# Root of the row norms in a layered attention kernel: Newton step as a product and a sum over values laid side by side

**Profile.** One profiled execution on the slowest core, in us unless ns is written; L12 is line 12 of the kernel. 1 busy time (PEld: TensorE's weight loads), 2 busy tenths in 40 slices (PEclk: granted clock), 3 DMA queues, 4 the chain that ended last, 5 costly groups with the idle time before them and its releaser, 6 DMA issues. The chain is left out here.

```text
span 429.9 us, 10808 instructions; the slowest of 8 cores (426.6 to 429.9 us)
## 1 busy us (share of the span) xinstructions
PE 372.8 (87%) x3915; PEld 262.7 (61%) x3915; DVE 308.0 (72%) x685; ACT 312.1 (73%) x580; POOL 236.0 (55%) x189
## 2 busy tenths in 40 slices
PE   4957665899999999999999999999999999998574
PEld 2425332575767667576766757676675767667463
DVE  2773759678778787877878787787878778783602
ACT  2654114498797979879897988979798797976532
POOL 7440106576666577466675746865586666545110
PEclk9966559799999999999999999999999999998966
DMA  8920003045316353063440447413544321303000
GB/s 183 336 89 2 0 2 98 0 109 117 81 50 188 95 135 87 8 176 115 119 131 8 112 143 120 144 37 85 163 105 122 80 51 50 90 11 95 7 2 6
DMA packets 16756, 38.16 MB, mean 89 GB/s; under 512 B 3264, under 2 KB 4928, under 8 KB 15936
## 3 DMA queue, kind: packets, MB, share of 16 engines
q1 hardware_dynamic: 16704, 37.47, 32.9%
HBM read 19.17 MB, written 0.20 MB: 45 GB/s over the span
## 5 line engine op out<-in xcount | busy, mean ns | idle before, releaser
L754 POOL TENSOR_TENSOR ts<-u 128x1024 f32<-128x1024 f32 x36 | 84.9, 2360 | 63.9 <-DVE u L924 63.5
L1023 PE MATMUL pH<-w,xT 128*128 128x512 f32 x144 | 76.8, 622 | 2.4 <-ACT xT L805 2.4
L759 POOL TENSOR_TENSOR ts<-ts,rs 128x1024 f32<-128x1024 f32 x36 | 67.8, 1904 | 10.9 <-DVE rs L914 10.9
L921 DVE TENSOR_TENSOR u<-pH,tab 128x512 f32<-128x512 f32 x72 | 49.6, 688 | 27.5 <-ACT sq L812 26.9
L765 POOL TENSOR_TENSOR pr<-pr,den 128x512 f32<-128x512 f32 x36 | 36.9, 1044 | 55.8 <-DVE den L949 55.8
L812 ACT ACTIVATE sq<-pH 128x512 f32<-128x512 f32 x72 | 42.4, 592 | 9.5 <-PE pH L1023 9.1
L924 DVE TENSOR_TENSOR u<-pH,tab 128x512 f32<-128x512 f32 x72 | 49.0, 680 | 0.0
L1032 PE MATMUL pT<-consts,ts 128*128 128x128 f32 x288 | 43.2, 286 | 4.9 <-POOL ts L759 4.9
L1069 PEld LDWEIGHTS pT<-pBD,vp 128*64 128x64 f32 x1152 | 37.8, 146 | 13.3 <-ACT pBD L861 13.3
L795 ACT ACT_TABLE_LOAD x35 | 44.9, 1283 | 0.6
L841 ACT ACTIVATE qBD<-pT 64x512 f32<-64x512 f32 x72 | 42.6, 592 | 3.6 <-PE pT L1032 2.7
(11 more groups left out here) (153 smaller groups left out, 630.7 us busy)
## 6 DMA issues: line engine op xcount, KB each, us to landing
vp<-vb SPq DMA_DIRECT2D x108, 128.0 KB, 2.4
w<-in_Wqkv SPq DMA_DIRECT2D x6, 1536.0 KB, 8.3
vp<-vb SPq DMA_DIRECT2D x60, 64.0 KB, 2.0
ffn<-in_ffn SPq DMA_DIRECT2D x6, 537.0 KB, 8.4
wo<-in_Wo SPq DMA_DIRECT2D x6, 512.0 KB, 7.2
rows<-in_rows SPq DMA_DIRECT2D x6, 192.0 KB, 6.5
att<-in_att SPq DMA_DIRECT2D x1, 384.0 KB, 5.8
consts<-in_consts SPq DMA_DIRECT2D x1, 384.0 KB, 10.3
```

What stands on the lines that cost most here:

```text
L754: nc.gpsimd.tensor_tensor(ts[:, i], u1[:, i], u2[:, i], ALU.add).then_inc(added[i], 1)
L759: nc.gpsimd.tensor_tensor(part, part, bcast(rs[:, i * H:(i + 1) * H], DH), ALU.mult)\
L921: nc.vector.tensor_tensor(u1[:, j, cols].rearrange("p (h d) -> p h d", d=DH), bank[:].rearrange("p (h d) -> p h d", d=DH), over_heads(tab[ ...
L1023: nc.tensor.matmul(ring.bank(kind, m, i)[:], xT[:, l % 2, t * P:(t + 1) * P], w[:, l % 2, c * HALF:(c + 1) * HALF], start=True, stop=True) ...
```

**Old kernel.**

| what | before |
|---|---|
| time, median of 3 runs | 432.2 us (431.21 to 433.56) |
| time of the profiled execution | 431.67 us |
| its span, slowest core | 429.9 us |
| TensorE busy | 372.8 us (87%) |
| ScalarE busy | 312.1 us (73%) |
| VectorE busy | 308.0 us (72%) |
| GpSimd busy | 236.0 us (55%) |

**Computes.**

```python
def l2norm(t):
    return t / jnp.maximum(jnp.linalg.norm(t, axis=-1, keepdims=True), 1e-12)

def attn_layer(x, Wqkv, qs, ksc, Wo):
    qkv = x @ Wqkv
    q, k, v = jnp.split(qkv, 3, -1)            # then split in 16 heads of 64
    q = l2norm(q) * qs
    k = l2norm(k) * ksc
    q = q * cos * scale + rotate_half(q) * sin * scale
    inv = 1.0 / scale
    k = k * cos * inv + rotate_half(k) * sin * inv
    out = local_attention(q, k, v)             # windows of 32, each looks one window back
    return out @ Wo

for i in range(6):
    x = attn_layer(shift_tokens(x), ...) + x
    x = ffn_layer(shift_tokens(x), ...) + x
```

**Change tried.** ScalarE's Exp now writes the root twice, into two neighbouring columns of a tile z of 5 values per sum, and a ScalarE copy writes the root times -65536/3 into a third. The floored sum lies in the fourth. VectorE multiplies the four in one row reduction (giving -(1/3) * 65536 * sum * r0^3) and adds r0 in a second row reduction. The factor 1.5 of the Newton step is in the constant rotary tables, computed on the host. The first VectorE step waits for the copy, and the copy waits for Exp.

```diff
--- before.py
+++ after.py
@@ -47,6 +47,7 @@
 NORM_FLOOR2 = 1e-24
 UNITS = DEPTH * OWN
 ROOT_GAIN = 256.0
+ROOT_K = -ROOT_GAIN * ROOT_GAIN / 3.0
 EXP_SET, GELU_SET = "natural_log_exp_and_others", "gelu_and_others"
 
 
@@ -663,7 +664,9 @@
             return ctx.enter_context(nc.psum_tensor(name, [P, HALF], F32))
 
         sq = sb("sq", [P, 2, INNER])
-        ss, sf, ln, r0, nt, rs = (sb(n, [P, 2 * H]) for n in ("ss", "sf", "ln", "r0", "nt", "rs"))
+        ss, ln, rs = (sb(n, [P, 2 * H]) for n in ("ss", "ln", "rs"))
+
+        z = sb("z", [P, 2 * H, 5])
         u1, u2, ts = (sb(n, [P, 2, INNER]) for n in ("u1", "u2", "ts"))
         vb = sb("vb", [P, 2, 2, HALF])
         mx = sb("mx", [P, 2, 8])
@@ -684,8 +687,8 @@
 
         tab_ready = sems["tab_ready"]
         sq_ready, norm_done = sig("sq_ready", 4), sig("norm_done", 2)
-        floored, ln_done, rooted, newton_a, newton_b, rs_ready = (sig(n) for n in (
-            "floored", "ln_done", "rooted", "newton_a", "newton_b", "rs_ready"))
+        floored, ln_done, exp_root, rooted, newton_a, rs_ready = (sig(n) for n in (
+            "floored", "ln_done", "exp_root", "rooted", "newton_a", "rs_ready"))
         added, scaled = sig("rope_added", 2), sig("rope_scaled", 2)
         v_moved = [sem(f"v_moved{t}") for t in range(OWN)]
         max_done, exp_done = sig("max_done", 2), sig("exp_done", 2)
@@ -815,10 +818,12 @@
 
                     use(EXP_SET)
                     floored.wait(act, m)
-                    nc.scalar.activation(ln[:], sf[:], ACT.Ln, scale=ROOT_GAIN * ROOT_GAIN).then_inc(ln_done[0], 1)
+                    nc.scalar.activation(ln[:], z[:, :, 4], ACT.Ln, scale=ROOT_GAIN * ROOT_GAIN).then_inc(ln_done[0], 1)
                     ln_done.wait(act, m)
                     rs_ready.wait(act, m - 1)
-                    nc.scalar.activation(r0[:], ln[:], ACT.Exp, scale=-0.5).then_inc(rooted[0], 1)
+                    nc.scalar.activation(z[:, :, 1:3], bcast(ln[:], 2), ACT.Exp, scale=-0.5).then_inc(exp_root[0], 1)
+                    exp_root.wait(act, m)
+                    nc.scalar.activation(z[:, :, 3], z[:, :, 1], ACT.Copy, scale=ROOT_K).then_inc(rooted[0], 1)
                 elif kind == "v":
                     tr.filled(act, kind, m, i)
                     if m >= 2:
@@ -900,18 +905,15 @@
                     norm_done.wait(dve, m, 0)
                     norm_done.wait(dve, m, 1)
                     rooted.wait(dve, m - 1)
-                    nc.vector.scalar_tensor_tensor(sf[:], ss[:], NORM_FLOOR2, ss[:], ALU.max, ALU.max).then_inc(floored[0], 1)
+                    nc.vector.scalar_tensor_tensor(z[:, :, 4], ss[:], NORM_FLOOR2, ss[:], ALU.max, ALU.max).then_inc(floored[0], 1)
                 elif kind == "newton":
 
                     rooted.wait(dve, m)
-                    nc.vector.scalar_tensor_tensor(nt[:], sf[:], -0.5 * ROOT_GAIN * ROOT_GAIN, r0[:], ALU.mult, ALU.mult)\
-                        .then_inc(newton_a[0], 1)
+                    nc.vector.tensor_reduce(z[:, :, 0], z[:, :, 1:5], AX.X, ALU.mult).then_inc(newton_a[0], 1)
                     newton_a.wait(dve, m)
-                    nc.vector.tensor_tensor(nt[:], nt[:], r0[:], ALU.mult).then_inc(newton_b[0], 1)
-                    newton_b.wait(dve, m)
                     for j in range(2):
                         scaled.wait(dve, m - 1, j)
-                    nc.vector.scalar_tensor_tensor(rs[:], nt[:], 1.5, r0[:], ALU.add, ALU.mult).then_inc(rs_ready[0], 1)
+                    nc.vector.tensor_reduce(rs[:], z[:, :, 0:2], AX.X, ALU.add).then_inc(rs_ready[0], 1)
                 elif kind == "rotate":
                     j, hh = divmod(i, 2)
                     sq_ready.wait(dve, m, i)
@@ -1153,7 +1155,7 @@
     power = ((pos - L // 2) / (WIN // 2)).astype(f)
     scale = np.power(base[None, :], power[:, None], dtype=f)
     cos, sin = np.cos(ang).astype(f), np.sin(ang).astype(f)
-    scale, unscale = scale * f(ROOT_GAIN), f(ROOT_GAIN) / scale
+    scale, unscale = scale * f(1.5 * ROOT_GAIN), f(1.5 * ROOT_GAIN) / scale
     rot = np.empty((4, OWN * P, DH), f)
     for i, (s, m) in enumerate(((scale, QK_SCALE), (unscale, 1.0))):
         rot[2 * i] = np.concatenate([cos * s, cos * s], -1) * f(m)
```

**After the run.** The edit cost 1.0% of the run time.

| | before | after |
|---|---|---|
| median time | 432.2 us | 436.94 us |
| ratio | | 1.010, 95% interval 1.0062 to 1.0138 |
| profiled execution | 431.67 us | 435.98 us |
| its span, slowest core | 429.9 us | 434.2 us |
| VectorE busy | 308.0 us | 300.5 us |

A forecast was written before the change was run, and what follows sets the result against it. TensorE, nearly full, and ScalarE, running without a pause, were taken to share the critical path. Of 2.7 to 4.7 us over 18 units, 3.2 was added to 432.2, giving 435.4 us, range 431.8 to 438.2.

The forecast's parts named there:

- the direction: Whole kernel: slower, chance 0.58; within half a per cent 0.29; faster 0.13.
- the path: ScalarE to TensorE: the copy delays squares, probability and output evictions, and so the output projection; 0.15 to 0.26 us a unit.
- the projection's first matmul, at 205.94: Output projection on TensorE: taken to start at 205.94 us, after the last output eviction it needs ends at 205.77.
- the copy's 0.26 us: ScalarE after Exp: the dependent copy moves everything behind it by about 0.26 us, the distance from Ln to Exp.
- some 0.1 us: Between last output eviction and output projection: some 0.1 us of slack once the hand-over is counted.
- the stated 0.15 to 0.26 us a unit: Part of each unit's copy said to reach TensorE and not be given back; over 18 units 2.7 to 4.7 us.
- not every unit need be this tight: The total: reason for adding 3.2 us, a little less than the middle of 2.7 to 4.7 us.
- as early as before or 0.1 us sooner: VectorE's root rs: three steps become two, offsetting the copy, so it comes about as early, perhaps 0.1 us sooner.
- being earlier would buy nothing: GpSimd's scale to TensorE: first scaled half ready at 203.7 us, taken at 205.01, with 1.3 us to spare.
- well under 0.3 us: VectorE's two reduces of 128 and 64 elements: each well under 0.3 us, by the long reduce's 1207 ns for 1024.
- the old first step of 0.45 us: VectorE's first of three old steps: read as taking 0.45 us, which the change would remove.

**Why the prediction held: the direction and the path, with its terms mis-sized.**

**The main cause.** The slowdown comes from the ScalarE copy that waits for Exp. It stands in a stretch in which the profile shows no idle time of ScalarE, from the evictions of v to the evictions of the rotated q. With the copy taken out of the new kernel (and its factor left out of the computation) the time went from 436.94 to 431.45 us, from 1.010 to 0.998 of the old kernel's; a waiting copy added alone to the old kernel, into a tile that nobody reads, gave 434.79 us, two of them 438.49 us. The distance from Ln to the next square, here called the train, was 0.40 us in the old kernel. Over the variants the first 0.13 to 0.15 us of growth were free and all growth beyond went into each unit (one tile of one layer) one for one: growth by 0.26, 0.37 and 0.52 us gave units longer by 0.13, 0.22 and 0.39 us.

**How ScalarE's delay reaches TensorE.** The path was foreseen: the output projection hangs on ScalarE's last eviction of the values' result (its copy out of TensorE's output buffer). TensorE runs the projection as weight loads and matmuls. In both kernels its first weight load starts right behind that eviction: in the old one the eviction ended at 205.77 us and the load started at 205.83, in the new one 207.48 and 207.53. The prediction compared the eviction with the projection's first matmul, at 205.94. But from its first weight load to its last matmul the projection took 2.05 to 2.06 us in every variant, whether the load had its lead of 0.11 us on the first matmul (matmuls 1.95 us) or, as in the new kernel, none (2.05 us). So the start of the weight load counts. From Ln it came at 5.56 us in the old kernel, at 5.68 with one waiting copy, at 5.79 in the new kernel and at 5.95 with two waiting copies: later by 0.12, 0.23 and 0.39 us, which is what the units grew by, within 0.01 us.

**Size of the train's growth.** The prediction took the copy's 0.26 us as all of it. It was 0.37 us: Exp stands 0.29 instead of 0.26 us behind Ln, whose input is now read with a stride of five values (its instruction took 263 instead of 231 ns), the copy stands 0.31 us behind the Exp that now writes 64 values, and the square starts 0.17 instead of 0.14 us behind the last small step. Too small by 0.11 us. These extra parts cost nothing by themselves: with the copy out, the train was 0.48 us and the units as before. Behind a copy that has used up the slack they count in full, which is why the new kernel's units grew by 0.22 us and those of the old kernel with a copy by 0.13.

**Size and place of the slack.** It was put at some 0.1 us, read at the hand-over to the projection. There it was 0.01 us: the weight load stood 0.06 us behind the end of the eviction in the old kernel, and 0.05 us wherever the eviction was late. The other 0.12 us lay upstream: in the old kernel the first eviction of the values' result started 0.61 us behind the square ahead of it, in the new one 0.50, and 0.49 in the two with added waiting copies. The error in the growth and that in the slack partly cancel. That the 0.22 us lies in the stated 0.15 to 0.26 us a unit is in part luck.

**The total.** The forecast of 435.4 us was 1.5 us under the measured 436.94. The sum was taken below the middle of its terms "because not every unit need be this tight". That step was wrong: all steady units grew, 14 of them on core 0 from 262.80 to 266.15 us together (3.35 us). The ends gave some of it back. Call GpSimd's multiplication of q and k by the root the scale: the distance between the last two scales was 18.86 us in the new kernel, 19.07 in the old one, and 19.38 in the new one with the old VectorE steps. From the first scale to the last, core 0 took 2.99 us more. The slowest core was 4.3 us longer; it reached its first scale at 73.7 us, against 72.4 for the old kernel's slowest core. That start also moves with the first block, which the change does not touch: it lay between 71.4 and 76.1 us over the cores of the old kernel with a copy that does not wait, whose time was as before. How much of the last microsecond is such scatter is left open; the interval of the ratio stands for 2.7 to 6.0 us.

**VectorE's side.** It was said that the root would come as early as before or 0.1 us sooner, and that being earlier would buy nothing. From Exp to GpSimd's scale it was 1.23 us after and 1.25 before. In the old kernel with the root made 0.45 us later on VectorE, the time was 1.0013 of before (0.9993 to 1.0034) and the units stayed at 18.63 and 18.86 us: that path has slack. With the three old VectorE steps put back into the new kernel it was 1.41 us from Exp to the scale, and the steady units did not change either. The two reductions took 0.29 and 0.23 us, and the first is not "well under 0.3 us": by the pace of the long reduction, 1207 ns for 1024 values, it would have been 0.15 and 0.08 us, and a short one takes more than its share. What was misread is the old first step of 0.45 us: it was not all its own work, as the last section shows. The same step took 0.19 us where GpSimd was idle, so more than half of what the change removed there was a wait for GpSimd.

The Trainium skill, page "VectorE: DVE Perf Modes", section on the TRN2 errata, has a formula for an fp32 addition of two inputs, (N + 151) / 0.96 ns. An estimate from it for reductions of 128 and 64 values is 291 and 224 ns, and the trace agrees here with 288 and 226 ns.

**What to carry to other kernels.**

In this kernel, moving a multiplication from an engine with slack to one whose instructions run back to back cost its full time beyond the slack downstream, small as it was. Measure that engine's train (start of the first step to start of the first unrelated one), not the busy time, and follow it to the point where the next engine needs it: here the slack on that way was some 0.13 us. At a hand-over to TensorE, compare with the start of the weight load and not with the first matmul: the gap to the matmul looked like 0.17 us, and 0.01 us of it was slack. If a small extra step must go there, let it read something that is ready: a copy of 32 values lengthened the train by 0.12 us without a wait, which was free here (432.18 us, 0.9995 of the old kernel's time), and by 0.26 us with a wait for the instruction ahead of it (434.79 us, 1.0042).

**What the runs showed of the hardware.**

**A two-input VectorE step is held by a running GpSimd instruction, a one-input row reduction is not.** The old first Newton step took 193 to 759 ns for the same 128x32 values. Its end follows GpSimd's: in 17 of the 18 units of core 0 a GpSimd instruction was running when it started, and it ended 44 to 48 ns behind that one; in the other unit it took 193 ns. VectorE and GpSimd in the kernel before:

```profile
123.95 2.05 POOL L765 TENSOR_TENSOR pr<-pr,den 128x512 f32<-128x512 f32 x2 [3.38 <-DVE den L949]
...
125.60 0.44 DVE L907 SCALAR_TENSOR_TENSOR nt<-sf,r 128x32 f32<-128x32 f32 x1 [0.79 <-ACT r L821]
126.08 0.19 DVE L910 TENSOR_TENSOR nt<-nt,r 128x32 f32<-128x32 f32 x1
```

GpSimd is done at 126.00 us, the step at 126.04; the next one, with GpSimd idle, takes 0.19. In the new kernel without the copy, the row product lies wholly inside GpSimd's two instructions (122.19 to 124.23) and takes its usual 0.29 us:

```profile
122.19 2.04 POOL L768 TENSOR_TENSOR pr<-pr,den 128x512 f32<-128x512 f32 x2 [3.38 <-DVE den L949]
...
123.93 0.29 DVE L910 TENSOR_REDUCE z<-z 128x32 f32<-128x128 f32 x1 [0.87 <-ACT z L824]
```

That kernel's root therefore reaches GpSimd sooner: it waits 0.32 us for it instead of 0.58, and yet the steady units are no shorter, which again shows that path's slack. The Trainium skill, page "SBUF — State Buffer", section "Who interferes with whom", says that a VectorE instruction with two SBUF inputs contends with a GpSimd instruction that reads SBUF, and one with at most one SBUF input does not, outside the modes that use two ports; the trace agrees with both, by the 0.44 and 0.29 us.

**Small ScalarE steps overlap unless they wait.** An activation of 32 values takes 0.21 to 0.23 us in the record of the old kernel with a copy that does not wait, but the next instruction starts 0.12 to 0.14 us behind it where it waits for nothing, and 0.26 us behind where it waits for its result: Exp behind Ln, and in another variant the waiting copy behind Exp.
